# The start of ffn3 made partly in attention3's last steps, partly between ffn3's first units

## What was changed

A new class, Ffn3Input, holds ffn3's norms, turned rows, weights and their semaphores, and lives through both stages. attention3 gets side steps for half 0: statistics at step 38, the square root at 42, the normalization at 51, the turn and the routing products as two extra entries in TensorE's order (each takes a pair of PSUM banks) after steps 54 and 57, and the split of the first two weights behind steps 60 and 62. The exponentials move from a tile of their own to w2T and the context's tile, whose contents are no longer needed then. ffn3 starts with unit 0; half 1's norm, turn and routing products lie between units 0, 1 and 2, and the choice of experts comes one unit later.

```diff
+class Ffn3Input:
...
+    def load_first(self, sp):
+        sp.dma_start(self.w_r[:, :, :], ...).then_inc(self.s_wr, 16)
+        for n in range(self.RING):
+            self.load(sp, n)
...
+    def logits(self, pe, half, one_bank):
+        pe.wait_ge(self.s_wr, 16)
+        pe.wait_ge(self.s_xl, KD * (half + 1))
+        ops = [(self.w_r[:, k, :], x[:, k, half * HTOK:(half + 1) * HTOK]) for k in range(KD) for x in self.xT.parts]
...
@@ attention3
+    SIDE = {54: "rows", 57: "logits"}
+    STATS, ROOT, SCALE = 38, 42, 51
+    HIGH, LOW, LOGIT = 55, 56, 59
+    SPLIT_NEXT = (60, 62)
...
+        if i - AHEAD in SIDE:
+            products.append((SIDE[i - AHEAD], 0))
...
+                sp.wait_ge(s_sT, HT * UT)
+                following.load_first(sp)
...
+                    elif kind == "rows":
+                        free_banks(n)
+                        following.turn(pe, 0, side_banks("rows"))
+                    elif kind == "logits":
+                        free_banks(n)
+                        following.logits(pe, 0, side_banks("logits")[0])
... ScalarE
+                    if i == ROOT:
+                        following.norms[0].scalar(nc, act, m.eps)
+                    if i == HIGH:
+                        following.turned_high(act, 0, side_banks("rows"))
+                    if i == LOGIT:
+                        act.wait_ge(following.s_logit, 1)
+                        nc.scalar.copy(following.scoreT[:, 0:HTOK], side_banks("logits")[0][0:E3, :]).then_inc(following.s_logit_sb, 1)
+                    if i in SPLIT_NEXT:
+                        following.weights_high(act, SPLIT_NEXT.index(i))
+                nc.scalar.activation(root[:, :], m.eps[:, 0:1], ACT.Sqrt)
... VectorE
+                        if i == STATS:
+                            dve.wait_ge(s_x, HT)
+                            following.norms[0].vector_stats(nc, dve, m.x_all)
+                        if i == SCALE:
+                            following.norms[0].vector_rstd(nc, dve)
+                            for j in range(HT):
+                                following.norms[0].vector_xn(nc, m.x_all, j)
+                        if i == LOW:
+                            following.turned_low(dve, 0, side_banks("rows"))
+                        if i - 1 in SPLIT_NEXT:
+                            following.weights_low(dve, SPLIT_NEXT.index(i - 1))
                 invert(NT - 1)
                 result(NT - 1)
@@ ffn3, TensorE
-                for half in range(HALVES):
-                    transpose_norm(nc, pe, norms[half], m.ident, (bank[4 + 2 * half], bank[5 + 2 * half]), s_xT[half])
...
-                gate_up(0)
...
+                gate_up(0)
+                given.turn(pe, 1, bank[6:8])
+                down(0)
+                gate_up(1)
+                given.logits(pe, 1, bank[6])
+                gate_up(2)
... (scores turned here)
+                for n in range(1, NU):
+                    if 2 < n + 1 < NU:
+                        gate_up(n + 1)
+                    down(n)
@@ ffn3, ScalarE
+                norms[1].scalar(nc, act, m.eps)
+                nc.scalar.activation(warm[:, :], m.eps[:, 0:1], ACT.Silu)
...
+                    if n == 0:
+                        given.turned_high(act, 1, bank[6:8])
+                    if n == 1:
+                        act.wait_ge(given.s_logit, HALVES)
+                        nc.scalar.activation(scoreT[:, 0:HTOK], scoreT[:, 0:HTOK], ACT.Sigmoid).then_inc(s_scoreT, 1)
+                        nc.scalar.activation(scoreT[:, HTOK:], bank[6][0:E3, :], ACT.Sigmoid).then_inc(s_scoreT, 1)
+                        nc.scalar.activation(warm[:, :], m.eps[:, 0:1], ACT.Silu)
+                        act.wait_ge(s_turned, 1)
+                        nc.scalar.copy(score[:, :, :].rearrange("p t e -> p (t e)"), bank[7][:, 0:NT * E3]).then_inc(s_score, 1)
@@ ffn3, VectorE
+                norms[1].vector(nc, dve, m.x_all[:, HT:, :])
...
                 hidden(0)
                 hidden_low(0)
+                given.turned_low(dve, 1, bank[6:8])
...
-                    if n == 0:
+                    if n == 1:
                         routed()
```

More of the change, by code:

```diff
@@ L1779, in turned, with __init__, sb, load @@
         self.nc.vector.tensor_copy(self.negT[:, j, :], one_bank.bitcast(BF16)[0:4 * self.UT, 0:P]).then_inc(self.s_negT_sb, 1)
+class Ffn3Input:
+    RING = 3
+    SLOTS = 3
+    GU = 2 * KD
+    ALL = slice(None)
+    def __init__(self, nc, ctx, sems, d, m):
+        def sb(name, shape, dt=F32):
+            return ctx.enter_context(nc.sbuf_tensor(name, shape, dt))
+        self.nc, self.d, self.m = nc, d, m
+        xn = m.packed[:, 2, :].bitcast(F32).rearrange("p (j n) -> p j n", n=D)
+        self.norms = [Norm(nc, ctx, sems, f"f3_{half}", xn[:, half * HT:(half + 1) * HT, :]) for half in range(HALVES)]
+        self.xT = Split(lambda part: sb(f"f3_xT_{part}", [P, KD, T], F32R))
+        self.scoreT = m.ctx_all[0:E3, :, :].rearrange("p j n -> p (j n)")[:, 0:T]
+        self.w = Split(lambda part: sb(f"f3_w_{part}", [P, self.SLOTS, self.GU + KD, F3], F32R))
+        of_queries = m.packed[:, 0:2, :].rearrange("p g n -> p (g n)").bitcast(F32)
+        self.w_raw = of_queries[:, 0:self.RING * (self.GU + KD) * F3].rearrange("p (r i f) -> p r i f", r=self.RING, f=F3)
+        self.w_r = sb("f3_wroute", [P, KD, E3])
+        self.s_load = [sems(f"f3_load{i}") for i in range(self.RING)]
+        self.s_wr = sems("f3_load_route")
+        self.s_xT = [sems(f"f3_xT_psum{half}") for half in range(HALVES)]
+        self.s_xh = sems("f3_xT_high")
+        self.s_xl = sems("f3_xT_low")
+        self.s_wh = sems("f3_w_high")
+        self.s_wl = sems("f3_w_low")
+        self.s_logit = sems("f3_logits")
+        self.s_logit_sb = sems("f3_logits_sbuf")
+    def load(self, sp, n):
+        d, slot = self.d, n % self.RING
+        w_gu = self.w_raw[:, slot, 0:self.GU, :].rearrange("p (k g) f -> p k (g f)", g=2)
+        w_d = self.w_raw[:, slot, self.GU:, :].rearrange("p k f -> p (k f)")
+        if n >= self.RING:
+            sp.wait_ge(self.s_wl, n - self.RING + 1)
+        if n == 0:
+            sp.dma_start(w_gu[:, :, 0:F3], d["L3_ffn_shared_gate_w"].rearrange("(k p) f -> p k f", p=P)).then_inc(self.s_load[slot], 16)
+            sp.dma_start(w_gu[:, :, F3:], d["L3_ffn_shared_up_w"].rearrange("(k p) f -> p k f", p=P)).then_inc(self.s_load[slot], 16)
+            sp.dma_start(w_d, d["L3_ffn_shared_down_w"]).then_inc(self.s_load[slot], 16)
+        else:
+            sp.dma_start(w_gu, d["L3_ffn_experts_gate_up"][n - 1].rearrange("(k p) f -> p k f", p=P)).then_inc(self.s_load[slot], 16)
+            sp.dma_start(w_d, d["L3_ffn_experts_down"][n - 1]).then_inc(self.s_load[slot], 16)
+    def load_first(self, sp):
+        sp.dma_start(self.w_r[:, :, :], self.d["L3_ffn_gate_w"].rearrange("(k p) e -> p k e", p=P)).then_inc(self.s_wr, 16)
+        for n in range(self.RING):
+            self.load(sp, n)
+    def loaded(self, n):
+        return 32 * (n // self.RING + 1) + (16 if n % self.RING == 0 else 0)
+    def weights_high(self, act, n):
+        act.wait_ge(self.s_load[n % self.RING], self.loaded(n))
+        self.nc.scalar.copy(self.w.high((self.ALL, n % self.SLOTS)), self.w_raw[:, n % self.RING, :, :]).then_inc(self.s_wh, 1)
+    def weights_low(self, dve, n):
+        dve.wait_ge(self.s_wh, n + 1)
+        self.nc.vector.tensor_tensor(self.w.low((self.ALL, n % self.SLOTS)), self.w_raw[:, n % self.RING, :, :],
+                                     self.w.high((self.ALL, n % self.SLOTS)).bitcast(F32), ALU.subtract).then_inc(self.s_wl, 1)
+    def turn(self, pe, half, banks):
+        transpose_norm(self.nc, pe, self.norms[half], self.m.ident, banks, self.s_xT[half])
+    def turned_high(self, act, half, banks):
+        act.wait_ge(self.s_xT[half], 1)
+        for k in range(KD):
+            self.nc.scalar.copy(self.xT.high((self.ALL, k, slice(half * HTOK, (half + 1) * HTOK))), banks[k][:, :]).then_inc(self.s_xh, 1)
+    def turned_low(self, dve, half, banks):
+        for k in range(KD):
+            at = (self.ALL, k, slice(half * HTOK, (half + 1) * HTOK))
+            dve.wait_ge(self.s_xh, KD * half + k + 1)
+            self.nc.vector.tensor_tensor(self.xT.low(at), banks[k][:, :], self.xT.high(at).bitcast(F32), ALU.subtract).then_inc(self.s_xl, 1)
+    def logits(self, pe, half, one_bank):
+        pe.wait_ge(self.s_wr, 16)
+        pe.wait_ge(self.s_xl, KD * (half + 1))
+        ops = [(self.w_r[:, k, :], x[:, k, half * HTOK:(half + 1) * HTOK]) for k in range(KD) for x in self.xT.parts]
+        for i, (left, right) in enumerate(ops):
+            mm = self.nc.tensor.matmul(one_bank[0:E3, :], left, right.bitcast(F32), start=(i == 0), stop=(i == len(ops) - 1))
+        mm.then_inc(self.s_logit, 1)
@@ L2049, in _, with attention3 @@
                 add(1)
-def attention3(nc, sems, m, bank, given):
+def attention3(nc, sems, m, bank, given, following):
     NP = NT * H3
@@ L2083, in attention3 @@
```

(111 more changed lines are left out.)

## What the kernel has to compute

```python
def _L3_xattn_ref(q, k, v, gamma):
    ...
    qk = jnp.einsum('bhdq,bhdl->bhql', qh, kh) * scale
    sm = jax.nn.softmax(qk, axis=-1)
    ret = jnp.einsum('bhql,bhdl->bhdq', sm, vh)
    ...
    return gamma * ret

def _L3_ffn_ref(...):
    ...
    scores = jax.nn.sigmoid((x @ gate_w).astype(jnp.float32))
    _, selected = jax.lax.top_k(scores + expert_bias[None, :], K)
    ...
    shared = jax.nn.silu(x @ shared_gate_w) * (x @ shared_up_w) @ shared_down_w
    for e in range(E):
        g, u = jnp.split(x @ experts_gate_up[e], 2, axis=-1)
        routed = routed + comb[:, e:e + 1] * (jax.nn.silu(g) * u @ experts_down[e])
    return (shared + routed).reshape(b, s, h)

x = x + _L3_xattn_ref(_layernorm(x, axis=-1), ctx_2048, ctx_2048, L3_xattn_gamma)
x = x + _L3_ffn_ref(_layernorm(x, axis=-1), ...)
```

## Baseline

| | |
|---|---|
| median of three runs | 943.39 us |
| profiled execution, its own time | 942.82 us |
| span of its trace | 941.0 us |
| granted TensorE clock, mean | 0.813 |
| TensorE (PE) busy | 737.7 us, 78% |
| VectorE (DVE) busy | 741.0 us, 79% |
| ScalarE (ACT) busy | 524.5 us, 56% |
| GpSimd (POOL) busy | 287.0 us, 30% |

### Its profile

The page is one execution under the profiler, slowest core; times in us unless marked ns, Lnnn a source line. Parts: engine busy times, 40 slices in busy tenths (PEclk is TensorE's granted clock), DMA queues, the critical chain, the costliest instruction groups (busy, mean ns, idle before and its releaser), DMA issues. The chain is left out here.

```text
span 941.0 us, 15494 instructions
## 1 busy us (share of the span) xinstructions
PE 737.7 (78%) x5679; PEld 488.9 (52%) x5679; DVE 741.0 (79%) x1312; ACT 524.5 (56%) x825; POOL 287.0 (30%) x350
## 2 busy tenths in 40 slices
PE   5976646777786747985659998996798849899997
PEld 4764412333332334763548886772222225788886
DVE  5897669999999976988959767767788684787776
ACT  1495348887787845853446655444745643334332
POOL 2810067766667640001000000005988830000000
PEclk9978955555555557996869999997989979999999
DMA  9368135655665620120000298200211011111101
GB/s 319 119 114 162 48 65 84 110 102 102 101 102 88 103 46 12 34 46 12 0 1 1 52 164 140 51 1 2 69 37 36 3 53 33 52 51 51 35 17 46
DMA packets 150076, 62.68 MB, mean 67 GB/s; under 512 B 118896, under 2 KB 145648, under 8 KB 150000
## 3 DMA queue, kind: packets, MB, share of 16 engines
q1 hardware_dynamic: 148784, 61.39, 31.2%
q10 hardware_dynamic: 1216, 0.30, 0.1%
HBM read 26.67 MB, written 7.41 MB: 36 GB/s over the span
## 5 line engine op out<-in xcount | busy, mean ns | idle before, releaser
L1022 ACT ACTIVATE a_probs_pair<-banks,a_bias,a_qscale 128x1024 uint8<-128x1024 f32 x128 | 154.5, 1209 | 41.1 <-DVE a_bias L1070 35.1
L1066 DVE TENSOR_REDUCE a_top<-banks 128x1 f32<-128x1024 f32 x128 | 155.6, 1216 | 10.8 <-PE banks L921 10.8
L905 POOL CAST a_probsT<-a_probs_pairT 128x1024 bf16<-128x1024 uint8 x128 | 128.7, 1044 | 56.1 <-DMA a_probs_pairT<-a_probs_pair 29.4
L921 PE MATMUL banks<-kT,a_qT 48*128 48x512 bf16 x256 | 77.4, 605 | 56.8 <-ACT a_probs_pair L1022 53.6
L1774 DVE TENSOR_REDUCE a_negtop<-banks 128x4 bf16<-128x1024 f32 x64 | 76.5, 1215 | 21.9 <-PE banks L1762 21.9
L2222 ACT ACTIVATE a_e<-banks 128x1024 f32<-128x1024 f32 x64 | 65.0, 1024 | 43.9 <-PE banks L2168 42.6
L2136 POOL TENSOR_TENSOR w2T<-a_e 128x512 f32<-128x512 f32 x64 | 80.6, 1281 | 14.7 <-ACT a_e L2222 14.4
L921 PEld LDWEIGHTS banks<-kT,a_qT 48*128 48x128 bf16 x256 | 13.3, 101 | 92.8 <-ACT a_probs_pair L1022 83.6
L932 PEld LDWEIGHTS banks<-v,a_probsT 128*128 128x128 bf16 x1024 | 35.4, 105 | 45.2 <-issue 23.0
L2502 DVE SCALAR_TENSOR_TENSOR x<-banks,f_comb,x 128x256 f32<-128x256 f32 x128 | 55.5, 477 | 0.2 <-PE banks L2383 0.2
L2416 ACT ACTIVATE f_silu<-banks 128x512 f32<-128x512 f32 x34 | 20.3, 597 | 61.1 <-PE banks L2352 61.1
(11 more groups left out here) (319 smaller groups left out, 1880.1 us busy)
## 6 DMA issues: line engine op xcount, KB each, us to landing
f_w_raw<-in_L_ffn_experts_gate_up SPq DMA_DIRECT2D x16, 256.0 KB, 2.7
k_parts_dram<-a_kop SPq DMA_DIRECT2D x4, 768.0 KB, 10.4
a_kop<-k_parts_dram SPq DMA_DIRECT2D x2, 1536.0 KB, 19.0
w2T<-in_L_ffn_w_gating SPq DMA_DIRECT2D x2, 1024.0 KB, 11.4
f_w_raw<-in_L_ffn_experts_down SPq DMA_DIRECT2D x16, 128.0 KB, 2.8
q_parts_dram<-a_parts SPq DMA_DIRECT2D x16, 96.0 KB, 2.3
w_packed<-q_parts_dram SPq DMA_DIRECT2D x8, 192.0 KB, 3.4
q_parts_dram<-a_parts_late SPq DMA_DIRECT2D x16, 96.0 KB, 1.9
```

Of the source, the lines that this page charges most:

```text
L905: nc.gpsimd.tensor_copy(aT[:, k % NV, e_, :, :].rearrange("p c q -> p (c q)"), twoT[:, k % NA, :, :].rearrange("p c q -> p (c q)").bitcast(U8)
L921: mm = nc.tensor.matmul(bank[2 * (u % NS) + c][:, :], qT[rows, j % 2, h, :], m.kT[rows, h, :], start=True, stop=True)
L1022: nc.scalar.activation(two[:, k % NA, :].bitcast(U8).rearrange("p (n two) -> p n two", two=2)[:, :, u % 2], m.two_banks[u % NS][:, :], ACT ...
L1066: nc.vector.tensor_reduce(top[:, at], m.two_banks[u % NS][:, :], X, ALU.max, negate=True).then_inc(s_top, 1)
```

## On the chip

The kernel needs nearly the same time, 0.46% more.

The changed kernel takes 946.3 us (median of 11 runs, 942.8 to 950.62) against 943.13 us of the kernel before beside it (939.75 to 944.63). The ratio is 1.0046, with a 95% interval of 1.003 to 1.0061: slower by nearly half a per cent. The profiled execution took 947.3 us, with a span of 945.5 us.

What follows compares the result with a forecast made beforehand. GpSimd was taken to set the pace in attention3's last steps, PE mostly the end from ffn3's first gate and up products on. 943.4 - 11 (ffn3) + 6.5 (attention3) = 938.9 us, range 933.5 to 944.5.

Steps and rivals of the forecast that it cites:

- 11 us gained in ffn3: In ffn3: 18.4 us removed, less half 1's routing products, the hidden-value wait and perhaps 1 us of table loads and waits.
- 6.5 us lost in attention3: In attention3: about 2.5 us on PE, 1.5 statistics and table changes, 1.5 weights' low parts, 1 normalization stalls.
- the overlap in attention3: On PE in attention3: half 0's turn and routing products, partly covered as exponentials run ahead of GpSimd, cost about 2.5 us.
- the preamble: At ffn3's start, from first statistics to first gate and up products: 18.4 us without a unit on PE, all removed.
- the normalization would stall by about 1 us: On VectorE in attention3: half 0's normalization stalls against GpSimd, about 1 us.
- the strongest way to a slower kernel: In attention3: normalization stalls, routing products and weights' low parts delay it by about 13 us; 945.5 us; slower by over 0.2%: 0.15.
- Statistics and square root: In attention3: statistics on a VectorE busy with tops and two table changes on ScalarE cost about 1.5 us.
- Splitting two weights ahead of the last inversion: Near attention3's end: the low parts of two weights just ahead of the last inversion cost about 1.5 us.
- half 1's routing products: Inside ffn3, now between units: about 4.5 us given back.
- the turn and the wait for the hidden values: In ffn3 before the first down products: a wait of 2.7 us, less half 1's turn within it, so about 2.
- the low clock at the start: At ffn3's start: a slow clock of 0.50, no cost counted because the preamble's products had it too.

Runs made afterwards that it cites:

- With both moves: Against the changed kernel, half 0's normalization put behind the last turned maxima and its routing products behind attention3's last values; 942.09 us, ratio 0.9992 to the kernel before.

## Afterwards

### Why the prediction of a faster kernel was wrong

The forecast was 938.9 us (933.5 to 944.5), from 11 us gained in ffn3 and 6.5 us lost in attention3. Measured were 946.3 us: by the traces ffn3 gained 7.1 us and attention3 lost 10.25. Both stages were read with the right sign, and both sums were off by almost 4 us, to the same side. The step that failed by most is the overlap in attention3: half 0's normalization, turn and routing products were to cost 3.5 us there, partly covered, and cost 7.1.

**The main cause.** What was put into attention3 lengthened it by 10.25 us, more than the 7.14 us by which ffn3 became shorter. Of the 10.25 us, 7.14 lie in one stretch, which holds half 0's normalization, its turn and its routing products: 17.27 us, 10.13 before the change. With the routing products moved behind the last values and the normalization behind the last turned maxima, this stretch took 12.19 us and the kernel 942.09 us, against 942.02 of the kernel before beside it. So the slowdown comes from the place of these two blocks in the order of the instructions. With half 0's work taken out of attention3 altogether, and only the first weights and the new places of the exponentials left there, the stage took 125.02 us, 0.95 more than before the change.

That no gain is left either comes from the preamble, which the two halves shared. With half 0 prepared in attention3 and half 1 ahead of unit 0, unit 0 still started 12.0 us after the first statistics and not 18.4, ffn3 was only 5.2 us shorter than before (174.16 to 168.95), and the kernel took 948.61 us against 942.92. With half 1 between the units and half 0 ahead of unit 0, unit 0 started after 6.9 us, ffn3 was 5.4 us longer than before (179.58), and the kernel took 950.4 us against 942.02. Only both moves together take the preamble away. With half 1 between the units, half 0 in attention3 costs 9.30 us there and saves 12.56 us in ffn3; with half 1 ahead of unit 0, it and the first weights cost 10.25 us and save 5.2.

**That PE's work in attention3 would be partly covered (about 2.5 us of a turn and the routing products): wrong.** Before the change the exponentials run ahead of GpSimd, which never waits for them from 745 to 755 us, and this was taken for cover. But PE's order holds the next scores behind the routing products, ScalarE then waits for scores, and GpSimd for ScalarE: these two waited 3.72 and 3.44 us just behind the 3.4 us of products. Taken out of that place, the products gave back 3.40 us. Together with the normalization's stalls, the next term, this one had been put at 3.5 us; the stretch that holds both grew by 7.14. A PE that is busy for 8.72 of 10 us, in a ring in which the engines wait for each other's buffers, has no room for a block of 3.4 us.

**That the normalization would stall by about 1 us: too little, and it blocked others.** Its four instructions took 4.24 us, where the same four took 1.38 in ffn3 with GpSimd idle. Ahead of the last turned maxima on VectorE, they kept the scores waiting for 2.73 us. One step later the stretch was 1.65 us shorter; the rest of the wait moved to the turn and the split. The prediction had named both mechanisms as the strongest way to a slower kernel, with attention3 13 us longer and 945.5 us in all, and gave a slower kernel a chance of 0.15. These two came, and attention3 grew by 10.25 us; the third part of it, that the weights' low parts delay the end of attention3, hardly did (0.69 us). That 945.5 is so near the measured time is partly luck, since it still counted on 11 us from ffn3. The Trainium skill, in "SBUF — State Buffer" under "Terms", says that VectorE and GpSimd arbitrate for a shared pair of SBUF ports, held exclusively for a full instruction, and that the loser blocks. The 4.24 against 1.38 us agree with such blocking; that these ports are its cause was not isolated by a run.

**Statistics and square root, put at 1.5 us, went with 2.85 us of growth.** The statistics, 1.8 us of work, came in a stretch in which VectorE is busy 9.54 of 10 us, and the stretch grew by 1.73 us. But the clock was 0.50 there for at least 4.25 us, with PE busy for 4.12 of them; before the change the like drop came two tiles earlier, in a stretch that took 15.00 us and not 14.58. Taken together the two stretches grew by 1.31 us, and no run has the statistics without the clock. The square root brought two table loads of 1.28 us on ScalarE, and its stretch grew by 1.12 us.

**Splitting two weights ahead of the last inversion, put at 1.5 us, cost 0.7.** GpSimd has pauses there now, and the addition ahead of the split took 0.98 us. In the kernel with half 0 back in ffn3 it took 7.07 us, as before the change, and the same split then cost 1.18 us, near the forecast.

**That ffn3 would gain 11 us: it gained 7.1.** Removed were 18.3 of the 18.4 us between the first statistics and unit 0. Given back were, from the chain: half 1's routing products, 3.54 us (put at 4.5, from a mean that held products at half clock); the turn and the wait for the hidden values, 783.03 to 785.80, 2.77 us (put at 2); and a wait for the scores of 0.4. The step that failed here is that the low clock at the start would cost nothing, since the preamble's products had it too. The granted clock was 0.50 from 775 to 780 us, PE having idled ahead of unit 0 as it had ahead of the preamble. The first gate and up products took 4.40 us, not 2.93, and the first down products 1.68, not 1.43: 1.7 us, of which about 1 is made up for by the routing products, which were priced at a clock that was low in part and ran at full clock. Before the change part of the low clock fell into time in which PE waited anyway. After the wait behind the choice of experts, where the clock was 0.50 from 810 to 815 us, two groups of products took 2.93 + 4.01 = 6.94 us, where the like took 2.63 + 3.37 = 6.00 before, at a clock that was low for a shorter time (0.75 from 805 to 810 us). Neither this nor the next term was in the forecast. Every later unit takes 0.04 us longer (2.77 + 1.45 against 2.75 + 1.43), about 1 us over the stage. These come to about 10.4 of the 11.1 us given back; the other 0.7 us are not traced.

### What to carry to other kernels

Before work is moved out of a preamble, ask how long the preamble is without it: if two halves share one chain, taking one away frees less than half, here 6.4 of 18.4 us with the first weights' split among them. In a ring of engines with a few buffers, a block of work put into one engine's order can cost its full length, as these 3.4 us did, unless the ring has that much idle time at that very place; a place where the engine idles anyway, such as behind its last instruction of the stage, is worth more than one some steps earlier. And work for VectorE is to be priced by what stands behind it in its order, and by what it takes beside a busy GpSimd.

### What the runs showed of the hardware that was not expected

- The clock after a short pause can fall either way. With both moves, and with the routing products alone moved, PE idled for 2.60 us ahead of ffn3 behind the same products. The first twelve products took 4.59 us in the one profile, with the clock down to 0.69 over that stretch, and ran at full clock in the other.
- Before the change, VectorE's last addition but one took 7.07 us (754.71 to 761.78) beside GpSimd instructions of about 1.24 us each that followed each other without a gap until 761.50: the same kind of addition took 0.42 us with GpSimd idle. So it waited through several of them, and not only for the one under way. It took 7.07 us again in the kernel with half 0 back in ffn3.
- The units of ffn3 take 4.22 us in every kernel that has the change's memory layout, half 0 in ffn3 included, and 4.18 before, at a granted clock of 1.00 in both. What makes the difference was not tried.
